# Masked keys and queries of an attention stage brought by transfers, and most masks of the row maxima added by VectorE

**Profile.** How to read it: one execution, slowest core, us unless ns; L and a number is a source line. 1 busy time by engine, 2 the same in 40 slices (tenths; PEclk the granted TensorE clock), 3 DMA queues, 4 the chain that set the end, 5 groups by cost and what they waited for, 6 DMA issues and landing times. The chain is left out here.

```text
span 770.6 us, 15723 instructions
## 1 busy us (share of the span) xinstructions
PE 612.9 (80%) x4488; PEld 444.1 (58%) x4489; DVE 573.2 (74%) x1283; ACT 426.2 (55%) x765; POOL 404.0 (52%) x592
## 2 busy tenths in 40 slices
PE   3778899999999999999965444048999999999910
PEld 2444555555555555555554433037888888888810
DVE  5967888888888888888517997984666666666687
ACT  2653677777777777777821233124555555555532
POOL 5120455555555555555627544356666666666435
PEclk9985999999999999999987555578999999999965
DMA  5010122222222222222278910001111111111165
GB/s 144 0 26 21 46 67 66 69 69 63 62 69 69 69 69 69 69 68 71 60 196 220 329 57 30 0 0 42 49 46 46 44 44 46 46 45 46 34 180 158
DMA packets 50886, 55.94 MB, mean 73 GB/s; under 512 B 7456, under 2 KB 32544, under 8 KB 50848
## 3 DMA queue, kind: packets, MB, share of 16 engines
q1 hardware_dynamic: 45168, 44.91, 20.6%
q0 software_dynamic: 4672, 9.45, 4.5%
q10 hardware_dynamic: 1008, 1.11, 0.6%
HBM read 25.04 MB, written 17.56 MB: 55 GB/s over the span
## 5 line engine op out<-in xcount | busy, mean ns | idle before, releaser
L450 DVE TENSOR_REDUCE b_row_max<-b_max_ps 128x1 f32<-128x512 f32 (+2 forms) x384 | 175.1, 508 | 48.9 <-PE b_max_ps L486 43.6
L642 POOL TENSOR_SCALAR_AFFINE_SELECT b_probs<-b_probs 128x256 f32<-128x256 f32 (+1 forms) x320 | 109.2, 369 | 160.3 <-ACT b_probs L596 160.0
L596 ACT ACTIVATE b_probs<-b_ab_ps 128x1024 f32<-128x1024 f32 x128 | 128.8, 1020 | 27.4 <-PE b_ab_ps L509 27.3
L484 PE MATMUL b_max_ps<-k_bf,q_own 128*128 (+4 forms) x512 | 127.6, 315 | 9.6 <-DVE b_above L457 4.3
L484 PEld LDWEIGHTS b_max_ps<-k_bf,q_own 128*128 128x128 bf16 x512 | 50.4, 98 | 91.3 <-DVE b_row_max L450 52.2
L1220 POOL DMA_INDIRECT y_rows<-d_y,dst x72 | 70.9, 985 | 55.5 <-DVE d_y L1387 55.5
L486 PE MATMUL b_max_ps<-b_above,b_ident_bf 128*128 128x128 bf16 x512 | 97.2, 226 | 0.0
L509 PE MATMUL b_ab_ps<-q_pack,b_k_own 128*128 128x512 f32 (+2 forms) x384 | 92.8, 350 | 1.0 <-POOL b_k_own L636 0.4
L1373 DVE TENSOR_TENSOR d_g<-d_silu,d_ps 128x512 f32<-128x512 f32 x72 | 49.5, 688 | 53.7 <-ACT d_silu L1321 36.9
L531 PE MATMUL b_o_ps<-b_probs,v_aug 128*32 128x512 f32 (+3 forms) x1024 | 87.6, 441 | 2.4 <-POOL b_probs L642 2.4
L1214 POOL DMA_INDIRECT d_h<-h_rows,src x72 | 69.7, 969 | 31.7 <-issue 21.5
(11 more groups left out here) (200 smaller groups left out, 1255.9 us busy)
## 6 DMA issues: line engine op xcount, KB each, us to landing
sums<-out_T SPq DMA_DIRECT2D x32, 256.0 KB, 2.0
k_pack<-k_hi SPq DMA_DIRECT2D x64, 64.0 KB, 2.0
q_pack<-q_hi SPq DMA_DIRECT2D x64, 64.0 KB
w_lo<-in_w_T SPq DMA_DIRECT2D x4, 1024.0 KB, 8.9
d_y_both<-y_rows SPq DMA_DIRECT2D x8, 512.0 KB, 7.2
a_x<-in_x SPq DMA_DIRECT2D x4, 512.0 KB, 8.2
k_pack<-k_lo SPq DMA_DIRECT2D x32, 64.0 KB, 1.9
q_pack<-q_lo SPq DMA_DIRECT2D x32, 64.0 KB
```

The lines of the kernel that those rows point to most:

```text
L450: last = nc.vector.reduce_max(row_max[:, par, i, j:j + 1], bank[:, c:c + 128 * (i + 1)], AX.X)
L484: nc.tensor.matmul(bank[:, c:c + 128 * (i + 1)], q_own[:, gv, j, i * 128:(i + 1) * 128], k_bf[:, bass.ds(bv * L, 128 * (i + 1))], start=Tr ...
L596: nc.scalar.activation(probs[:, par, pair, 1024 * j:1024 * (j + 1)], ab_ps[:, 1024 * j:1024 * (j + 1)], ACT.Exp, scale=scale).then_inc(exp ...
L642: nc.gpsimd.affine_select(out=p, in_=p, pattern=pattern, compare_op=ALU.is_ge, fill=0.0, base=0, channel_multiplier=-1).then_inc(masked, 1)
```

**Old kernel.**

| | before |
|---|---|
| median of 3 runs | 773.13 us (768.49 to 773.19) |
| the profiled execution's own time | 772.35 us |
| its span | 770.6 us |
| TensorE busy | 612.9 us (80%) |
| VectorE busy | 573.2 us (74%) |
| ScalarE busy | 426.2 us (55%) |
| GpSimd busy | 404.0 us (52%) |
| 200 to 250 us (attention): PE, DVE, ACT, POOL busy | 47.93, 41.86, 37.02, 27.39 of 50.00 us |
| the same stretch: granted TensorE clock, DMA share | 1.00, 0.23 |

**Task.**

```python
mod = (_silu(L0_c) @ L0_wmod).reshape(L0_c.shape[0], 6, 1, -1)
...
h = _layernorm(x, axis=-1) * (1 + ca) + sa
...
scores = jnp.einsum('bhqd,bhkd->bhqk', q, k) / np.sqrt(DK)      # (8, 16, 512, 512)
causal = jnp.tril(jnp.ones((Lx, Lx), dtype=bool))
scores = jnp.where(causal[None, None], scores, -jnp.inf)
attn = jax.nn.softmax(scores, axis=-1)
out = jnp.einsum('bhqk,bhkd->bhqd', attn, v)
...
x = x + ga * (out @ W_out + b_out)
h = _layernorm(x, axis=-1) * (1 + cb) + sb
x = x + gb * ffn(h)        # top 2 of 8 experts
```

**Modification.**

`q_own` and `k_own` are no longer made by engines: transfers copy each head's eight rows straight to their place, in buffers whose other rows were zeroed once. `q_own` takes four transfers of SyncE a slot (three slots ahead). `k_own` takes four of SyncE (the high part in piece 1) and eight of GpSimd (pieces 2 and 3), in place of three transfers, two GpSimd and two ScalarE copies. The ones rows of `k_own` are set once. For all fills but the two-part one of 256 columns, the mask matmul is dropped; VectorE adds the mask (`above`, zeros and then a triangle of -1e30) and takes the maximum in one instruction. `k_pack` is gone. The core of the diff:

```diff
+def load_own_queries(sp, keep, b, g):
+
+    for j in range(HG):
+        rows = slice(S_ROW * g + DK * j, S_ROW * g + DK * (j + 1))
+        sp.dma_start(keep["q_own"][rows, g, j, :], keep["q_bf"][rows, bass.ds(b * L, L)]).then_inc(keep["q_own_in"][g], 16)
+
+
+def load_keys(queue, keep, landed, b, g, slots):
+
+    par, cols = g % 2, bass.ds(b * L, L)
+    for j in range(HG):
+        src = slice(S_ROW * g + DK * j, S_ROW * g + DK * (j + 1))
+        for slot in slots:
+            rows = slice(S_ROW * slot + DK * j, S_ROW * slot + DK * (j + 1))
+            piece = keep["k_lo" if slot == 2 else "k_hi"]
+            queue.dma_start(keep["k_own"][rows, par, j, :].bitcast(F32), piece[src, cols]).then_inc(landed[par], 16)
+
+
+def load_queries(sp, keep, b, g):
+
+    par, src, cols = g % 2, slice(S_ROW * g, S_ROW * (g + 1)), bass.ds(b * L, L)
+    for slot, piece in ((1, "q_hi"), (2, "q_hi"), (3, "q_lo")):
+        sp.dma_start(keep["q_pack"][S_ROW * slot:S_ROW * (slot + 1), par, :].bitcast(F32), keep[piece][src, cols])\
+            .then_inc(keep["q_in"][par], 16)
...
-            nc.gpsimd.memset(keep["k_pack"][:], 0.0).then_inc(zeroed, 1)
+            nc.gpsimd.memset(keep["k_own"][:].bitcast(F32), 0.0).then_inc(zeroed, 1)
             pool.wait_ge(set_in, 32)
-            pool.wait_ge(zeroed, 1)
-            nc.gpsimd.tensor_scalar(keep["k_pack"][:].rearrange("p a n -> p (a n)"),
-                                    keep["k_pack"][:].rearrange("p a n -> p (a n)"), one_rows[:], None, ALU.add)
+            nc.gpsimd.tensor_scalar(one_of_head[:], keep["head_mask"][:], one_rows[:], None, ALU.mult).then_inc(zeroed, 1)
+            pool.wait_ge(zeroed, 2)
+            for par in range(2):
+                for j in range(HG):
+                    last = nc.gpsimd.tensor_scalar(keep["k_own"][0:S_ROW, par, j, :], keep["k_own"][0:S_ROW, par, j, :].bitcast(F32),
+                                                   one_of_head[0:S_ROW, j:j + 1], None, ALU.add)
+            last.then_inc(packs_set, 1)
             with pool.Fori(0, NB) as b:
                 pool.wait_ge(hi_done, b * 2 + 1)
-                nc.gpsimd.tensor_copy(q_bf[:, bass.ds(b * L, L)], q_hi[:, bass.ds(b * L, L)])
+                nc.gpsimd.tensor_copy(q_bf[:, bass.ds(b * L, L)], q_hi[:, bass.ds(b * L, L)]).then_inc(q_bf_done, 1)
 
         @block.sync
         def _(sp):
             for i in range(NB // 2):
                 tiles = slice(2 * TB * i, 2 * TB * (i + 1))
                 sp.dma_start(x[:, tiles, :], io["x"][:, tiles, :]).then_inc(x_in[i], 16)
+            sp.wait_ge(packs_set, 1)
+            sp.wait_ge(q_bf_done, 1)
+            load_own_queries(sp, keep, 0, 0)
+            sp.wait_ge(lo_done, 1)
+            load_keys(sp, keep, keep["k_in"], 0, 0, (1,))
+            load_queries(sp, keep, 0, 0)
+            for g in range(1, G - 1):
+                load_own_queries(sp, keep, 0, g)
...
+        def masked_by_pe(parts):
+
+            return all(i == 1 for _, i, _ in parts)
...
+                    load_keys(sp, keep, k_in, *where(b, g, 1), (1,))
+                    load_queries(sp, keep, *where(b, g, 1))
                     sp.wait_ge(neg_done, u + 2)
                     load_max((g + 1) % G)
+                if ahead(u, 3):
+                    if not first(u, 1):
+                        sp.wait_ge(fill_done, u * NF)
+                    load_own_queries(sp, keep, *where(b, g, 3))
...
-            def own_queries(b, g):
-
-                for j in range(HG):
-                    own_head(b, g, j)
-
-            def own_head(b, g, j):
-                rows = slice(S_ROW * g, S_ROW * (g + 1))
-                nc.vector.tensor_scalar(q_own[rows, g, j, :], q_bf[rows, bass.ds(b * L, L)],
-                                        head_mask[rows, j:j + 1], None, ALU.mult).then_inc(q_own_done, 1)
-
-            def maxima(v, par, next_own=None):
-
+            def maxima(v, par):
 
                 for f, parts in enumerate(FILLS):
-                    if next_own and f in OWN_AT:
-                        own_head(*next_own, OWN_AT.index(f))
                     dve.wait_ge(fill_done, v * NF + f + 1)
-                    bank = max_ps[bank_of_fill(v, par, f)]
-                    if len(parts) == 2 and parts[1][1] == 1:
+                    at = bank_of_fill(v, par, f)
+                    if masked_by_pe(parts):
                         last = nc.vector.reduce_max(row_max[:, par, 1, parts[0][0]:parts[0][0] + 2],
-                                                    bank[:].rearrange("p (j n) -> p j n", j=2), AX.X)
+                                                    max_ps[at][:].rearrange("p (j n) -> p j n", j=2), AX.X)
                     else:
+                        dve.sem_inc(filled, 1)
                         for j, i, c in parts:
-                            last = nc.vector.reduce_max(row_max[:, par, i, j:j + 1],
-                                                        bank[:, c:c + 128 * (i + 1)], AX.X)
+                            n = 128 * (i + 1)
+                            last = nc.vector.tensor_tensor_reduce(unused[:, at, c:c + n], max_ps[at][:, c:c + n], above[:, L - n:L], 1.0,
+                                                                  -LOWEST, ALU.add, ALU.max, row_max[:, par, i, j:j + 1])
                     last.then_inc(red_done, 1)
...
-                    pe.wait_ge(q_own_done, v * HG + HG)
+                    pe.wait_ge(q_own_in[gv], bv * 64 + 64)
...
-                    nc.tensor.matmul(bank[:, c:c + 128 * (i + 1)], q_own[:, gv, j, i * 128:(i + 1) * 128],
-                                     k_bf[:, bass.ds(bv * L, 128 * (i + 1))], start=True, stop=False)
-                    last = nc.tensor.matmul(bank[:, c + 128 * i:c + 128 * (i + 1)], ident_bf[:], above[:],
-                                            start=False, stop=True)
+                    by_pe = masked_by_pe(FILLS[f])
+                    last = nc.tensor.matmul(bank[:, c:c + 128 * (i + 1)], q_own[:, gv, j, i * 128:(i + 1) * 128],
+                                            k_bf[:, bass.ds(bv * L, 128 * (i + 1))], start=True, stop=not by_pe)
+                    if by_pe:
+                        last = nc.tensor.matmul(bank[:, c + 128 * i:c + 128 * (i + 1)], ident_bf[:], above_bf[:],
+                                                start=False, stop=True)
                 last.then_inc(fill_done, 1)
...
-                    pe.wait_ge(own_pool, u * 2 + 2)
-                if j == 2:
-                    pe.wait_ge(own_act, u * 2 + 2)
+                    pe.wait_ge(k_in[par], uses(b, g) * 64)
+                    pe.wait_ge(k_pool_in[par], uses(b, g) * 128)
...
-            def own_keys(b, g, u):
-
-                act.wait_ge(k_in[g % 2], uses(b, g) * 48)
-                for j in (2, 3):
-                    nc.scalar.activation(k_own[:, g % 2, j, :], k_pack[:, g % 2, :], ACT.Copy,
-                                         scale=head_mask[:, j:j + 1]).then_inc(own_act, 1)
...
-                if ahead(u, 1):
-                    if not first(u, 1):
-                        act.wait_ge(c_done, u * 2)
-                    own_keys(*where(b, g, 1), u + 1)
...
-            def own_keys(b, g):
-
-                pool.wait_ge(k_in[g % 2], uses(b, g) * 48)
-                for j in (0, 1):
-                    nc.gpsimd.tensor_tensor(k_own[:, g % 2, j, :], k_pack[:, g % 2, :],
-                                            head_mask[:, j:j + 1].broadcast_to([128, L]), ALU.mult).then_inc(own_pool, 1)
+            load_keys(pool, keep, k_pool_in, 0, 0, (2, 3))
...
                 mask(b, g, u, 0)
                 if ahead(u, 1):
                     if not first(u, 1):
                         pool.wait_ge(c_done, u * 2)
-                    own_keys(*where(b, g, 1))
+                    load_keys(pool, keep, k_pool_in, *where(b, g, 1), (2, 3))
                 mask(b, g, u, 1)
```

More of the change, by code:

```diff
@@ L31 @@
 SA, CA, GA, SB_, CB, GB = range(6)
-BIG = 1e30
+BIG, LOWEST = 1e30, 3e38
 S_ROW = HG * DK
@@ L92, in qkv_phase @@
         hi_done, lo_done = sem("hi_done"), sem("lo_done")
-        set_in, zeroed = sem("set_in"), sem("zeroed")
-        one_rows = sb("one_rows", [128, 1])
+        set_in, zeroed, packs_set, q_bf_done = sem("set_in"), sem("zeroed"), sem("packs_set"), sem("q_bf_done")
+        one_rows, one_of_head = sb("one_rows", [128, 1]), sb("one_of_head", [128, HG])
         block = ctx.enter_context(nc.Block())
@@ L299 @@
 SLOT_ORDER = "s0 t s1 f2 w0 f2 w1 f1 w2 w3 f2 s2 f1 s3 f2".split()
-OWN_AT = (0, 2, 5, 8)
 def attention_phase(nc, io, keep):
@@ L314, in attention_phase @@
         q_bf, k_bf, v_all, ident = keep["q_bf"], keep["k_bf"], keep["v_all"], keep["ident"]
-        q_own, q_pack, k_pack, v_aug = keep["q_own"], keep["q_pack"], keep["k_pack"], keep["v_aug"]
-        head_mask, sums, den = keep["head_mask"], io["sums"], keep["den"]
+        q_own, q_pack, k_own, v_aug = keep["q_own"], keep["q_pack"], keep["k_own"], keep["v_aug"]
```

(43 more changed lines are left out.)

**Predicted.** It took late keys to bound the attention slots, through a GpSimd loop of 11.6 us against 10.0 us: 1.6 us more, 32 times, 51 us. Sum 773 + 51 = 824 us, between 780 and 890 us.

**After the run.** The kernel now needs 4.6% more time.

| | before | after |
|---|---|---|
| median | 773.04 us (768.49 to 773.19, 4 runs) | 807.82 us (805.78 to 809.46, 4 runs) |
| ratio to before, 95% interval | | 1.0458 (1.0416 to 1.0501) |
| the profiled execution's own time and span | 772.35, 770.6 us | 805.78, 804.0 us |
| TensorE, VectorE busy | 612.9, 573.2 us | 604.6, 529.6 us |
| ScalarE, GpSimd busy | 426.2, 404.0 us | 388.5, 477.7 us |

The change is 4.6% slower, near the 824 us that was forecast. Three engines do less work; GpSimd alone does more.

A forecast was written before the change was run, and what follows sets the result against it.

The forecast's parts named there:

- Transfers in place of copies cost GpSimd more than the copies: GpSimd, each attention slot: eight key transfer issues take about 5.2 us where two copies took 2.03 us.
- The loop, and that it binds: Attention slot: first scores, masks, GpSimd's issues and the last landing take 11.6 us against 10.0 us, setting the slot.
- 51 us in the sum: Whole attention stage: each slot 1.6 us longer, 32 times, adding 51 us to 773 us.
- Less work on TensorE, VectorE and ScalarE doesn't help while keys come late: Attention slots: dropped mask matmuls, four query copies and two key copies gain nothing if keys come late.
- Masks off TensorE are worth 0.7 us a slot once it leads again: TensorE, each attention slot: dropping 12 of 16 mask matmuls, 2.7 us at full duration but overlapped, saves an estimated 0.7 us.
- The way to the other side, about 750 us if issues were short enough: Attention slot: 0.4 us issues, loop 9.8 us or less, TensorE bounds at 9.3 us; faster by over 1%: chance 0.12.
- SyncE's 13 issues fit: SyncE, each attention slot: 13 transfer issues at some 0.6 us fit into the 11.6 us loop.

**Why the prediction was right.**

The main cause, shown: GpSimd issued the eight key transfers of the next slot only after it had masked this slot's first pair of heads, and the next slot's first scores needed the last of them. Scores, masks, eight issues and a landing so formed a loop of about 10.6 us where a slot had taken 10.02 us, and TensorE stood idle 40.5 us in all for keys. With nothing changed but the order on GpSimd, issues first and masks behind, the kernel took 774.36 us instead of 807.82, against 773.62 us of the kernel before, and the wait for keys fell to 3.1 us. With two more issues a slot it took 834.36 us.

- **Transfers in place of copies cost GpSimd more than the copies.** Right. I had put eight issues at 5.2 us; they took about 4.3 us, against 2.03 us for the two copies. GpSimd went from 404.0 to 477.7 us busy.
- **The loop, and that it binds.** Right in kind, too long by 1.0 us: I had 11.6 us. In the median over the slots the parts are 4.38 us from first scores to the first issue (I had 4.8), 3.75 us from the first issue to the last (I had 4.6, seven issues), 2.47 us from there to the next first scores (I had 2.2). The term most off is the issue: I took 0.65 us from two transfers at the start of the kernel, and eight-row transfers follow each other at about 0.54 us.
- **51 us in the sum.** It came out as about 34 us, and that it came out so near is in part luck. The forecast's 51 us was the longer slot alone, and by the measured slot of 10.57 us that term is 32 x 0.55 = 18 us: it was too big almost by a factor of three. The rest I had not seen. Of the 33.4 us between the two traces, 3.4 us lie ahead of the first scores and 21.2 us in the 30 slot intervals behind them: 30 x 0.55 = 16.5 us, 2.5 us in one slot of 13.05 us in which GpSimd paused for 2.96 us, and 2.2 us spread over others. The last interval, in which no maxima are left to compute and TensorE has less to do, had been 6.73 us (372.59 to 379.32); the loop and a second pause of 2.84 us made it 12.69 us (397.16 to 409.85), 6.0 us more. From there to the last copy of sums it took 13.21 us, not 10.91 us: TensorE had waited 6.97 us and was then granted 0.50 of its full clock until about 416 us, against 1.00 in that stretch before. Behind the attention it is 0.6 us.
- **What makes the start late** I had put at nothing. The projections already end late: the first fill of the attention ran at 57.80 us where it had run at 52.29 us. VectorE reached the normalization of the third sequence at 25.09 us where it had been 21.19 us. Between 12.04 and 24.46 us GpSimd ran its eight new set-up additions of ones to `k_own`, and VectorE's instructions on 8 columns, most of them 0.17 us long in the trace of before, took up to 0.77 us. That these additions are the cause was not tested.
- **Less work on TensorE, VectorE and ScalarE doesn't help while keys come late.** Right where it was tested: with the masks back on TensorE the kernel took 805.58 us, within 0.3% of the time with them gone. The query copies of VectorE and the key copies of ScalarE were not put back.
- **Masks off TensorE are worth 0.7 us a slot once it leads again.** Wrong, and it would have mattered had the loop been shorter: with that part alone on the kernel before, the slot was 9.92 us instead of 10.02 us and the kernel 773.52 us, no change. The duration of overlapped matmuls, 0.22 us, was no measure: TensorE's busy time fell by 4.7 us in all (612.9 to 608.2 us), 0.15 us a slot, and my estimate of 0.7 us, a quarter of the durations, was still too high.
- **The way to the other side, about 750 us if issues were short enough.** The condition was not met, but its time was wrong as well: with the loop cut open by GpSimd's new order the kernel took 774.36 us, not 750. There the slot is 9.83 us (I had 9.3) against 10.02 us, and the scores start 4.3 us later (75.86 against 71.56 us), which takes most of that back.
- **SyncE's 13 issues fit.** Right. Its four-transfer groups took 3.0 us each, and its last issue for a slot was out 4.7 us before GpSimd's.

The Trainium skill, page "DMA: Bandwidth & Descriptors", section "Anatomy of one DMA", gives a fixed cost of about 2.0 us for a transfer issued by GpSimd, most of it in the completion and not in the set-up. The trace agrees: 1.8 us in the median from issue to landing, and 2.47 us from the start of the last issue to the first scores.

The same page of the Trainium skill, section "Issuing engines are not separate DMA queues", says that starting transfers from several engines saves only the time it takes to start them, which is usually small beside the transfer. For one transfer of this kernel that is so: a start of 0.5 us, a landing of 1.8 us. But eight starts stand one behind the other on GpSimd and took 4.3 us, more than the landing, and here that sum set the time.

**What to carry to other kernels.**

Count a transfer first as time of the engine that issues it, here half a microsecond each on GpSimd and, from start to start on SyncE, 0.6 us for 32 rows and 0.77 us for 8 rows (fewer rows did not make it shorter), and look at what that engine must do before its first issue. When the consumer of one stage's data is also what the issuing engine waits for before the next load, add up the loop: wait, issues, landing. Before dropping many small transfers, try to issue them earlier: moving one call ahead of the masks gave back 33 us.

**What was not expected of the hardware.**

GpSimd made a pause of nearly 3 us ahead of an issue, for which the trace names no wait, twice in the attention of each kernel with its transfers. Timeline of GpSimd in the changed kernel:

```profile
238.43 1.01 POOL L649 TENSOR_SCALAR_AFFINE_SELECT b_probs<-b_probs 128x256 f32<-128x256 f32 x3 [0.72 <-ACT b_probs L614]
242.41 0.50 POOL L75 DMA_DIRECT2D k_own<-k_lo  x1 [2.96 <-issue]
...
404.37 0.50 POOL L75 DMA_DIRECT2D k_own<-k_lo  x1 [2.84 <-issue]
```

The two lie 120 issues apart (15 slots of eight). With the issues ahead of the masks they are again 120 issues apart (225.67 and 372.51 us, 3.05 and 2.85 us), and with ten issues a slot 12 slots apart (211.64 and 351.38 us), which is 120 as well. So in these kernels it went by issues, not by time. What GpSimd does there is open.

TensorE's clock fell behind the wait of 3.61 us for keys that such a pause caused. In windows of the changed kernel (stretch, length, busy time of PE, PEld, DVE, ACT and POOL, granted clock, DMA share, GB/s):

```profile
244.00:249.00 5.00, 1.35 (x10) 1.04 (x10) 1.38 (x5) 1.39 (x4) 4.14 (x10) 1.00 0.32 82
249.00:250.50 1.50, 1.50 (x9) 1.29 (x6) 0.00 (x0) 1.41 (x2) 0.40 (x2) 0.55 0.29 71
250.50:252.00 1.50, 1.50 (x9) 0.60 (x12) 0.49 (x1) 1.42 (x2) 0.48 (x3) 0.50 0.02 5
252.00:256.00 4.00, 4.00 (x41) 1.31 (x34) 2.89 (x13) 0.20 (x2) 3.78 (x9) 0.93 0.12 25
```

TensorE had worked 1.35 us of 5; then, with work again, it was granted 0.50, its lower level of 1.2 GHz, for about 3 us, and the three score matmuls of one head took 1.20 us (at 249.35) where they take 0.71 us at 1.00. The waits of 0.9 to 1.2 us of an ordinary slot brought no such fall (301.55 and 302.64 above), but it takes no pause of GpSimd: behind a wait of 1.60 us at 139.68 us, one slot after a wait of 1.44 us, the granted clock was 0.50 from 140 to 142 us, and the same three matmuls took 1.20 us (at 141.53). So in some slots the late keys cost more than the wait itself.

VectorE's add-and-maximum comes as two instructions, the second an accumulator read of 0.08 us; it overlaps its neighbours, and the main instruction took 0.69 us for 512 columns, as the plain reduction did.
